# A float16 output projection, and a new order of the stages, in a transformer block on one core

### What is the reference?

```python
x = x + attn(layernorm(x))
x = x + ffn(layernorm(x))

# attn: q, k of 16 features and v of 64 per head
q, k, v = split_heads(x @ Wq), split_heads(x @ Wk), split_heads(x @ Wv)
A = tril(taylor_exp(q) @ taylor_exp(k).T)      # 1 + s + s*s/2 with s = q.k / sqrt(16)
y = (A @ v) / (A.sum(-1) + 1e-12)
out = concat_heads(y) @ Wo                     # (256 x 1024) @ (1024 x 128), per batch

# ffn
_, idx = top_k(x[:, 0, :] @ Wr + br, 2)
h = gelu(x @ W1[idx] + b1[idx])
out = sum over the two experts of (h @ W2[idx] + b2[idx]) / 2
```

### What does the change do?

The output projection's two operands are each split in float16 halves: `wo` once, at the start (as a third group of weights, with its own power-of-two scale), and the normalised y of every batch, its high half by ScalarE and its low half by VectorE. The 16 float32 products of a batch become 48 float16 ones. It moves from the second slot to the third, with the experts' first product behind it. x2's transpose and the router move from the fourth slot to the end of the first slot of the next iteration, one batch later. The products of y with z come first in VectorE's iteration. Scaling of v moves from its copies into x1's sum, and GpSimd masks two pairs before it picks weights.

```diff
 SLOTS = [
-    [("q", HEAD), ("rowsum", SUM), ("k", HEAD), ("up", EXP)],
-    [("wo", OUT)],
+    [("q", HEAD), ("rowsum", SUM), ("k", HEAD), ("x2T", EXP), ("router", EXP)],
     [("v0", HEAD), ("v1", HEAD), ("v2", HEAD)],
-    [("x2T", OUT), ("v3", HEAD), ("down", EXP), ("router", OUT), ("xT", NORM)],
+    [("wo", OUT), ("up", EXP)],
+    [("v3", HEAD), ("down", EXP), ("xT", NORM)],
 ]
-SAME_BANK = {"router": "down"}
+SAME_BANK = {"router": "x2T"}
...
 project_out (TensorE)
-                                reach(pe, y_normed[p // 2], b - 1)
-                            last = pe.matmul(ps[:, t * D:(t + 1) * D], y_sb[par][:, p, c * P:(c + 1) * P], wo_sb[:, p, :],
-                                             start=(p == 0), stop=(p == PAIRS - 1))
+                                reach(pe, y_split[p // 2], b - 1)
+                            for n, (y, w) in enumerate(((y_hi, wo_hi), (y_hi, wo_lo), (y_lo, wo_hi))):
+                                last = pe.matmul(ps[:, t * D:(t + 1) * D], y[:, p, c * P:(c + 1) * P], w[:, p, :],
+                                                 start=(p == 0 and n == 0), stop=(p == PAIRS - 1 and n == 2))
...
 ScalarE, new
+                def high_y(g):
+                    reach(act, y_normed[g], b - 1)
+                    reach(act, unit_done["wo"], b - 2)
+                    nc.scalar.activation(y_hi[:, 2 * g:2 * g + 2, :], y_sb[par][:, 2 * g:2 * g + 2, :], ACT.Copy
+                                         ).then_inc(y_hi_done[g], 1)
...
 VectorE, new
+                def low_y(g):
+                    reach(dve, y_hi_done[g], b - 1)
+                    reach(dve, unit_done["wo"], b - 2)
+                    dve.tensor_tensor(y_lo[:, 2 * g:2 * g + 2, :], y_sb[par][:, 2 * g:2 * g + 2, :],
+                                      y_hi[:, 2 * g:2 * g + 2, :], ALU.subtract).then_inc(y_split[g], 1)
```

The order of each of the other engines' lists, in the loop, before and after:

```diff
 ScalarE
-square 0, 1; copy_y 2; high q; copy rowsum; high k; gelu; square 2; copy_y 3; square 3; square 4;
-copy_y 0; square 5; copy_v 0, 1, 2; square 6, 7; copy_y 1; copy x2T; copy_v 3; high xT
+square 0, 1; copy_y 2; high q; high_y 0, 1; copy rowsum; high k; copy x2T; high_y 2; square 2; high_y 3;
+square 3; copy_y 3; copy_v 0, 1, 2; square 4, 5; copy_y 0; gelu; square 6, 7; copy_y 1; copy_v 3; high xT
 VectorE
-add_one 0; low q; add_one 1; normalise 0, 1; low k; normalise 2, 3; add_one 2; moments of x; add_one 3;
-add_keys 0; z; x1 and its moments; add_one 4; norm of x; add_one 5; norm of x1; add_keys 1; add_one 6;
-add_keys 2; add_one 7; y_out; the router's choice; low xT; add_keys 3
+normalise 0, 1; add_one 0; low q; normalise 2, 3; add_one 1; low k; the router's choice; low_y 0, 1; z;
+low_y 2, 3; add_one 2, 3; moments of x; add_keys 0; add_one 4; norm of x; add_one 5; add_keys 1;
+x1 and its moments; add_one 6, 7; norm of x1; add_keys 2; y_out; low xT; add_keys 3
 GpSimd
-pick w1; mask 0; pick w2; mask 1; x1 + b2; mask 2; deviation of x; mask 3; deviation of x1; mask 4 to 7
+mask 0, 1; pick w1, w2; x1 + b2; mask 2, 3; deviation of x; mask 4, 5; deviation of x1; mask 6, 7
```

At the start, `wo` is loaded right after the first inputs, its largest magnitude is taken by VectorE in iteration 0 and its halves are made in iteration 1:

```diff
+                if isinstance(b, int) and b == 0:
+                    maxima(2)
+                    scale_weights(2)
+                    finish_scales(2)
+                if isinstance(b, int) and b == 1:
+                    split_weights("o")
```

More of the change, by code:

```diff
@@ L113, in pieces @@
 def pieces(parts):
-    wanted = [piece for slot in SLOTS for piece in slot if piece[1] in parts]
-    names = [name for name, _ in wanted]
-    return [(name, part) for name, part in wanted if SAME_BANK.get(name) not in names]
+    return [piece for slot in SLOTS for piece in slot if piece[1] in parts and piece[0] not in SAME_BANK]
 def banks_of(it):
@@ L195, in block_kernel @@
         wo_sb = sb("wo_sb", [P, PAIRS, D])
+        wo_hi = sb("wo_hi", [P, PAIRS, D], F16)
+        wo_lo = sb("wo_lo", [P, PAIRS, D], F16)
         w1_sb = sb("w1_sb", [P, E, F])
@@ L205, in block_kernel @@
         ones_2 = sb("ones_2", [2, P])
[L206 to L214, removed]
+        w_absmax = sb("w_absmax", [P, 3, 2])
+        w_top = sb("w_top", [2, 3])
+        w_floor = sb("w_floor", [2, 3])
+        w_top2 = sb("w_top2", [2, 3])
+        w_diag = sb("w_diag", [2, 3, 2])
+        w_pow2 = sb("w_pow2", [P, 3, 2])
+        w_inv = sb("w_inv", [P, 3, 2])
+        w_gain = sb("w_gain", [P, 3, 2])
+        out_pow2 = sb("out_pow2", [P, 1])
+        out_scale = sb("out_scale", [P, 1])
         qk_pow2 = sb("qk_pow2", [P, 1])
@@ L233, in block_kernel @@
         y_sb = [sb(f"y_sb{i}", [P, PAIRS, L]) for i in range(2)]
+        y_hi = sb("y_hi", [P, PAIRS, L], F16)
+        y_lo = sb("y_lo", [P, PAIRS, L], F16)
         rowsum = sb("rowsum", [P, 2 * L])
@@ L260, in block_kernel @@
         ps_m = [ctx.enter_context(nc.psum_tensor(f"ps_m{i}", [P, 512], F32)) for i in range(BANKS)]
-        w_loaded = {c: sem(f"w_{c}_loaded") for c in ("q", "k", "v")}
+        w_loaded = {c: sem(f"w_{c}_loaded") for c in ("q", "k", "v", "o")}
         rest_loaded = sem("rest_loaded")
@@ L271, in block_kernel @@
         scales_done = [sem(f"scales_done{g}") for g in range(2)]
-        w_hi_done = {c: sem(f"w_{c}_hi_done") for c in "qkv"}
-        w_split = {c: sem(f"w_{c}_split") for c in "qkv"}
+        w_hi_done = {c: sem(f"w_{c}_hi_done") for c in "qkvo"}
+        w_split = {c: sem(f"w_{c}_split") for c in "qkvo"}
         b2_halved = sem("b2_halved")
@@ L298, in block_kernel @@
         y_normed = [sem(f"y_normed{g}") for g in range(PAIRS // 2)]
+        y_hi_done = [sem(f"y_hi_done{g}") for g in range(PAIRS // 2)]
+        y_split = [sem(f"y_split{g}") for g in range(PAIRS // 2)]
         x1_done = sem("x1_done")
@@ L310, in block_kernel @@
         n_stack = 16 * 2
+        across = [ps_s[0][:, 0, :], ps_s[0][:, 1, :], ps_y[:, 0, :]]
+        wide = [ps_s[1][:, 0, :], ps_s[1][:, 1, :], ps_y[:, 1, :]]
         block = ctx.enter_context(nc.Block())
@@ L412, in _ @@
             pool.memset(ones_2[:, :], 1.0)
+            pool.memset(w_absmax[:, :, :], 1.0)
             pool.memset(minus_half[:, :], -0.5).then_inc(consts_done, 1)
@@ L430, in mask @@
                                        pattern=[[0, 2], [0, 2], [1, P]], channel_multiplier=-1).then_inc(masked[p], 1)
+                if it.attends:
+                    mask(0)
+                    mask(1)
                 if EXP in it.parts:
@@ L460, in run @@
                     mask(2)
+                    mask(3)
                 if NORM in it.parts:
@@ L463, in run @@
                 if it.attends:
-                    mask(3)
+                    mask(4)
+                    mask(5)
                 if OUT in it.parts:
@@ L467, in run @@
                 if it.attends:
-                    for p in range(4, PAIRS):
-                        mask(p)
+                    mask(6)
+                    mask(7)
             iterations(pool, B, run)
@@ L505, in copy_v @@
                 def copy_v(i):
-                    if isinstance(b, int) and b == -1:
-                        act.wait_ge(scales_done[1], 1)
                     reach(act, unit_done[f"v{i}"], b + 2)
                     nc.scalar.activation(v_sb[nxt][:, i // VC, (i % VC) * 512:(i % VC + 1) * 512], ps(f"v{i}")[:, :],
-                                         ACT.Copy, scale=v_scale[:, 0:1]).then_inc(v_ready[i], 1)
+                                         ACT.Copy).then_inc(v_ready[i], 1)
                 if isinstance(b, int) and b == 0:
@@ L514, in run @@
                 if isinstance(b, int) and b == 2:
[L515 removed]
+                    act.wait_ge(rest_loaded, 16 * 6)
                     b2_flat = b2_half[:, :, :].rearrange("p e d -> p (e d)")
@@ L524, in run @@
                     high_part("q", 0)
+                if OUT in it.parts:
+                    high_y(0)
+                    high_y(1)
                 if SUM in it.parts:
@@ L530, in run @@
                     high_part("k", 1)
+                if EXP in it.parts:
+                    reach(act, unit_done["x2T"], b - 2)
+                    reach(act, unit_done["up"], b - 3)
+                    nc.scalar.activation(x2T[:, :], ps("x2T")[:, 0:L], ACT.Copy).then_inc(x2T_copied, 1)
+                if OUT in it.parts:
+                    high_y(2)
+                if it.attends:
+                    square(2)
+                if OUT in it.parts:
+                    high_y(3)
+                if it.attends:
+                    square(3)
+                if SUM in it.parts:
+                    copy_y(3, 0, nxt)
+                if HEAD in it.parts:
+                    for i in range(3):
+                        copy_v(i)
+                if it.attends:
+                    square(4)
+                    square(5)
+                    copy_y(0, 1, par)
                 if EXP in it.parts:
@@ L559, in run @@
                     copy_y(1, 1, par)
[L560 to L563, removed]
                 if HEAD in it.parts:
@@ L576, in maxima @@
             def maxima(g):
```

(116 more changed lines are left out.)

39 lines of the change are left out of this document (6 added, 33 removed).

### What did one profiled run look like?

One profiled execution on the slowest core, in us unless ns is written; L12 is line 12 of the kernel. 1 busy time (PEld: TensorE's weight loads), 2 busy tenths in 40 slices (PEclk: granted clock), 3 DMA queues, 4 the chain that ended last, 5 costly groups with the idle time before them and its releaser, 6 DMA issues. The chain is left out here.

```text
span 697.0 us, 18121 instructions
## 1 busy us (share of the span) xinstructions
PE 654.8 (94%) x5958; PEld 436.0 (63%) x5958; DVE 523.4 (75%) x1279; ACT 460.4 (66%) x739; POOL 355.6 (51%) x651
## 2 busy tenths in 40 slices
PE   2889999999999999999999999999999999999854
PEld 1446666666666666766666666666666766665553
DVE  6576887778788877877887778788877878876621
ACT  1785777676667867766677676667776766677400
POOL 1343555555555555555555555555555555555521
PEclk9899999999999999999999999999999999999976
DMA  3476565666555656655565656555656655554330
GB/s 113 139 219 180 129 164 146 163 170 157 145 140 145 151 152 159 174 149 142 132 163 140 163 161 165 139 144 138 159 145 159 175 157 137 147 141 109 79 76 15
DMA packets 89388, 100.77 MB, mean 145 GB/s; under 512 B 16146, under 2 KB 76818, under 8 KB 85266
## 3 DMA queue, kind: packets, MB, share of 16 engines
q1 hardware_dynamic: 89362, 100.44, 55.4%
HBM read 78.39 MB, written 21.50 MB: 143 GB/s over the span
## 5 line engine op out<-in xcount | busy, mean ns | idle before, releaser
L429 POOL TENSOR_SCALAR_AFFINE_SELECT a_sb<-a_sb 128x512 f32<-128x512 f32 x256 | 186.9, 730 | 188.1 <-DVE a_sb L649 188.1
L487 ACT ACTIVATE a_sb<-ps_s,t_scale 128x768 f32<-128x768 f32 x256 | 223.9, 908 | 80.2 <-PE ps_s L822 79.1
L649 DVE TENSOR_SCALAR a_sb<-a_sb 128x768 f32<-128x768 f32 x256 | 163.4, 639 | 57.4 <-ACT a_sb L487 56.8
L839 PE MATMUL ps_y<-a_sb,v_sb 128*64 128x256 f32 (+1 forms) x2048 | 196.0, 334 | 0.0
L839 PEld LDWEIGHTS ps_y<-a_sb,v_sb 128*64 128x64 f32 x2048 | 127.7, 137 | 57.6 <-issue 21.0
L895 PE MATMUL ps_m<-wo_sb,y_sb 128*128 128x128 f32 x1024 | 123.6, 279 | 0.0
L895 PEld LDWEIGHTS ps_m<-wo_sb,y_sb 128*128 128x128 f32 x1024 | 117.9, 193 | 5.5 <-issue 5.3
L495 ACT ACTIVATE y_sb<-ps_y 128x512 f32<-128x512 f32 x128 | 77.9, 609 | 36.3 <-PE ps_y L839 36.3
L686 DVE TENSOR_TENSOR y_sb<-z_wide,y_sb 128x512 f32<-128x512 f32 x128 | 94.9, 781 | 0.0
L509 ACT ACTIVATE v_sb<-ps_m,v_scale 128x512 f32<-128x512 f32 x128 | 83.4, 711 | 8.3 <-PE ps_m L885 8.3
L655 DVE TENSOR_TENSOR a_sb<-a_sb 128x512 f32<-128x512 f32 x128 | 87.0, 679 | 0.5 <-POOL a_sb L429 0.5
(11 more groups left out here) (75 smaller groups left out, 781.1 us busy)
## 6 DMA issues: line engine op xcount, KB each, us to landing
z_wide<-inverse_sums SPq DMA_DIRECT2D x64, 512.0 KB, 6.6
qk_parts<-qk_parts_sb SPq DMA_DIRECT2D x64, 256.0 KB, 2.2
q_stack<-qk_parts SPq DMA_DIRECT2D x64, 256.0 KB, 3.0
k_stack<-qk_parts SPq DMA_DIRECT2D x64, 256.0 KB, 3.0
x_in<-in_L_attn_hidden_states SPq DMA_DIRECT2D x32, 128.0 KB, 7.2
x_res<-in_L_attn_hidden_states SPq DMA_DIRECT2D x32, 128.0 KB, 6.9
out<-y_out SPq DMA_DIRECT2D x32, 128.0 KB, 2.1
w_sb<-in_L_ffn_W SPq DMA_DIRECT2D x2, 512.0 KB
```

The costliest lines, as they stand in the source:

```text
L429: pool.affine_select(out=blocks, in_=blocks, compare_op=ALU.is_ge, fill=0.0, base=0, pattern=[[0, 2], [0, 2], [1, P]], channel_multiplier= ...
L487: nc.scalar.activation(a_sb[par][:, p, :, P:P + HC], ps_s[p % 2][:, :, 0:HC], ACT.Square, bias=1.0, scale=t_scale[:, 0:1]).then_inc(square ...
L649: dve.tensor_scalar(part, part, 1.0, None, ALU.add).then_inc(one_added[p], 1)
L839: last = pe.matmul(ps_y[i * DV:(i + 1) * DV, p % 2, 0:cols[1] - cols[0]], v_sb[side][:, t, h * DV:(h + 1) * DV], a_sb[side][:, p, i, cols[ ...
```

### How fast was the old version?

| what | value |
|---|---|
| median of three runs | 698.77 us (696.3 to 699.25) |
| profiled execution, own time | 699.17 us |
| profiled execution, span of the trace | 697.0 us |
| mean granted TensorE clock | 0.977 of full speed |
| TensorE busy | 654.8 us, 94% of the span, 5958 matmuls |
| VectorE busy | 523.4 us, 75% |
| ScalarE busy | 460.4 us, 66% |
| GpSimd busy | 355.6 us, 51% |

### What was expected?

The prediction took TensorE to bound the kernel, at 20.0 us per batch. The projection's gain was offset by waits, leaving 32 x 0.05 + 3, some 4 us more: 703 us, range 686 to 722 us.

### What happened to the run time?

The kernel now needs 10.1% more time.

The changed kernel takes 767.2 us (median of four runs, 765.23 to 772.4) beside 697.77 us for the kernel before (696.3 to 699.25; one run more than the three behind the 698.77 us above): a ratio of 1.1007, 95% interval 1.0946 to 1.1068. It is slower by a tenth.

What follows compares the result with a forecast made beforehand.

Steps and rivals of the forecast that it cites:

- Slower: Whole kernel: slower by over 0.5%, chance 0.51, against 0.30 for faster by over 0.5% and 0.19 for within 0.5%.
- Whatever TensorE no longer does shortens the kernel.: Steady state: TensorE, busy 99.87 of 100 us, sets the pace; work removed shortens the kernel, each new wait lengthens it.
- The term for the output projection: TensorE's output projection: 3.77 us per batch becomes 2.6 to 3.1 us, a gain of 0.7 to 1.1 us.
- TensorE stands for about 1.0 us per batch before the router.: Before the router's matmul: TensorE waits about 1.0 us per batch for ScalarE's copy of x2's transpose, cancelling the projection's gain.
- VectorE has little room left, which I put at 0.1 us per batch.: VectorE's four added subtractions: busy time rises from 16.0 to 18.7 of 20.0 us, costing TensorE 0.1 us per batch.
- the whole batch was to grow by 0.05 us: Each of 32 batches: net growth of 0.05 us after gains and waits.
- The start: Before the batches: three VectorE passes over 1,024 columns for wo's maximum and halves, about 1.3 us each, about 3 us.

### Why was the prediction wrong?

It said 703 us, 686 to 722, for a kernel that takes 767.2 us. Slower was right, at a stated chance of 0.51; the size was not, and neither was the reason given for it.

**Main cause.** The change made a loop through two engines that is longer than TensorE's own work. The router's choice moved from the end of the iteration to its middle. GpSimd's picks of the experts' weights wait for it, and in GpSimd's list the inverse deviation of the first norm stands behind those picks, x1 + b2 and two masks. VectorE needs that deviation for its norm, and makes the next choice only after it. From the choice to the norm are 8.76 us, from the norm to the next choice 13.41 us: 22.17 us per batch, where TensorE had set 20.06 us. With the deviation taken ahead of x1 + b2 and the masks, and nothing else changed, the kernel took 738.1 us in place of 767.2 (21.42 us per batch, and no fall of the clock in the steady part); with VectorE's subtractions for the low half left out as well, and with them part of the product, 692.1 us. In the kernel before, the choice was over at 315.3 us and the norm came at 328.1 us without waiting for GpSimd, whose deviation had been ready for 2.3 us.

**"Whatever TensorE no longer does shortens the kernel."** This held for the kernel before (99.87 of 100 us busy) and was carried over to the changed one, where it is false: TensorE stands 2.04 us per batch for VectorE's low half of xT. The term for the output projection itself was right: 3.77 us became 2.69 us, inside the 2.6 to 3.1 us predicted, and gained nothing. The Trainium skill, page "TensorE: Matmul & The Clock Gate", section "Wait — 56ns, not 53.3ns?", gives 55.6 ns from start to start for 128 columns at the full clock; the trace agrees, with 56 ns at a granted clock of 1.00 (48 matmuls from 311.39 to 314.08 us).

**"TensorE stands for about 1.0 us per batch before the router."** The wait is there, 0.74 us per batch (the copy that it is for took 0.38 us, not 0.44), but it is not what the time is made of. With x2's transpose and its copy put ahead of k, the kernel took 769.1 us, and a batch at the full clock still 22.17 us, though all of TensorE's waits for that copy had gone from 26.5 to 5.5 us. With the loop shortened (the deviation early, the subtractions left out) the same edit gave 0.2 us, 19.98 to 19.77 us per batch, and that lay in GpSimd's part of the loop.

**"VectorE has little room left, which I put at 0.1 us per batch."** This is the step that failed. The busy time was about right (18.7 us predicted, 18.4 us measured from 325.65 us in 400 us at 22.6 us a batch). But what VectorE waits for was not followed through the new lists: 2.25 us and 0.99 us per batch for GpSimd's deviations, on top of its work. TensorE's stop for VectorE was put at 0.1 us per batch, without a source, and measured 2.04 us; the whole batch was to grow by 0.05 us and grew by 2.11. The lists of all engines stood in the diff; the order "picks, x1 + b2, masks 2 and 3, deviation" behind a choice in mid-iteration was there to be read.

**Work beside the loop also counted.** The four subtractions for the low half do not stand between the norm and the next choice. Leaving them out took 2.7 us of VectorE's work and gave 1.3 us per batch (22.17 to 20.87), all of it in GpSimd's part: the first picks fell from 0.73 to 0.37 us (128 columns) and from 0.58 to 0.18 us (a single column), x1 + b2 from 1.00 to 0.73 us, and the picks of w2 rose from 0.29 to 0.52 us. What counts is which VectorE instruction a pick falls beside, and the subtractions are only one kind of it. The Trainium skill, page "SBUF — State Buffer", section "SBUF: two separate sides", says that GpSimd and a VectorE instruction with two SBUF inputs take turns at one pair of ports, each blocked for the other's whole instruction. The changed kernel's trace agrees for the first pick of a single column: it began inside a pair of subtractions that ended at 331.97 us, and ended at 332.02 us. That this is the cause of the longer picks was not tried by itself, and the second pair of picks took 0.64 and 0.51 us beside an adding of one, which has one input from SBUF.

**The fall of the clock was left out.** Nine batches of the changed kernel took 23.5 us in place of 22.2: TensorE's granted clock was 0.50 (1.2 GHz) just after the stop before q, and the row sums took 2.92 us in place of 1.92. That is 12 us of the 68 by which the 27 steady batches grew.

**The start.** The passes over wo's columns were put at 3 us more; the first four batches took 68.15 us in place of 65.21. These batches differ in more than the passes, so the agreement is in part luck.

### What carries over to other kernels?

When work moves between iterations on several engines that each go through a list in order, look in the new lists for a loop: from a value made in one iteration, through every list it holds up, back to the same value one iteration later. Its length is a lower bound of the iteration, whatever each engine's busy share is; here it was 22.17 us with no engine over 87% busy. The two parts of such a loop are not fixed: when 8.76 us became 6.68, the other part grew from 13.41 to 14.74 us, as instructions took longer with something new beside them. Short instructions that others wait for (here 0.9 us of deviation) belong ahead of long ones that wait for somebody themselves, and an edit that removes a wait of an engine outside the loop only moves its idle time.

### What did the runs show of the hardware?

- Removing a wait made a kernel slower. With the loop at 21.42 us, TensorE stood 1.68 us before q and 0.74 us before the router, and the granted clock stayed at 1.00 (738.1 us). With the second wait taken away it stood 2.03 us in one piece, the clock fell to 0.50 after every second such stop, and those batches took 22.98 us (759.6 us). That the longer piece is what brings the clock down was not tried by itself, and the changed kernel has pieces of 2.04 us with and without a fall behind them.
- VectorE's instructions took longer where GpSimd's x1 + b2 and masks ran beside them: with the deviation made early the norm of x took 1.26 us in place of 0.82 us, and a sum of 512 columns 1.12 us in place of 0.68 us. So taking 1.57 us from VectorE's wait gave 0.75 us per batch.
- GpSimd's copies did so too: one column took 0.65 us beside VectorE's subtractions, 0.51 us beside its adding of one, and 0.19 us in the kernel before at 317.26 us, where VectorE stood.
- GpSimd began its picks 1.64 us after the choice had ended (328.97 to 330.61 us), in which it reads two indices; no other row shows it busy then.
